# Eight-head attention inside a two-layer network: a separate pass for the row maxima, scores computed with the keys on partitions, and the normalised rows written by ScalarE

### What is the reference?

```python
x = x + L0_conv(ln(x, 1e-6))       # 8 heads of 16; each token attends to the 16 tokens of its own row
x = x + L0_ffn(ln(x, 1e-5))        # 8 experts 128 -> 512 -> 128, top 2, gelu
x = x + L1_conv(ln(x, 1e-6))       # 8 heads of 16; clamped 7 x 7 window in the 16 x 16 image
x = x + L1_ffn(ln(x, 1e-5))        # 8 experts, top 2, relu
# x: (8, 16, 16, 128) float32: 8 images of 256 tokens
# attention, in both layers:
qkv    = x @ w_qkv                               # 128 -> 3 x 8 heads x 16
scores = where(mask, q @ k.T * 16 ** -0.5, -inf)
out    = softmax(scores) @ v ; out = out @ w_proj (+ b_proj)
```

### What was edited?

In front of each image's attention, one step ahead, a maxima pass computes the scores of the high parts alone with the queries on partitions; VectorE reduces them, and the negated maxima are written into the constant tile that holds each query's mask classes. That tile is transposed (2 transposes per image) and copied to `max_t`. The scores are then computed a second time with the keys on partitions: per head and key block of 128 three matmuls with 32 rows contracted, the first of which adds both the mask and the negated maximum. ScalarE's exponential takes both key blocks of a head at once, without bias or row sum, and writes straight into `pT`. The row sums come from a column of ones in `v`, and VectorE takes their reciprocal from the output bank. The transposes of the probabilities, the copies of them and the matmuls of `keep_warm` inside the units are gone. In layer 1 the values are taken in 16 matmuls of 176 columns per image instead of 32 of 128, and their projection in 2 blocks instead of 4. The two normalised tensors are written by ScalarE as scale times x plus shift, with a shift that VectorE computes, instead of by VectorE. All projections run one step earlier, which adds a step at the start of the pipeline, and their buffers are rings of 3.

```diff
-WARM_UNIT = ((2, 1, 1, 1, 3, 3, 3, 3), (0,) * UNITS)
-ACT_COPIES = ((1, 3, 5, 7), (1, 2, 3, 5, 7))
+MAX_AT = (0, 2, 3, 5)
+STARTS = SIDE - KERNEL + 1
+RING = 3
+PT_RING = 4
 BIG = -1.0e30
 KW = (P, 11 * SIDE)
-NCH = (1, 2)
-KC = (KW[0] // NCH[0], KW[1] // NCH[1])
 K0 = ((0, P), (0, 5 * SIDE))
+QW, Q0 = KW, K0
...
+        classes, rows = np.zeros((32, 2 * P)), np.zeros((32, 2, 2 * P))
+        rows[0, 0], rows[1, 1] = 1, 1
+        if layer == 0:
+            for j in range(P // SIDE):
+                classes[2 + j] = tok % P // SIDE == j
+                rows[2 + j] = np.where(tok % P // SIDE == j, 0, BIG)[None, :]
+        else:
+            for axis, pos in enumerate((tok // SIDE, tok % SIDE)):
+                for j in range(STARTS):
+                    classes[2 + STARTS * axis + j] = np.clip(pos - KERNEL // 2, 0, SIDE - KERNEL) == j
+                    rows[2 + STARTS * axis + j] = np.where((pos >= j) & (pos < j + KERNEL), 0, BIG)[None, :]
+        parts[f"classes{layer}"] = np.tile(classes, (ROWS, 1))
+        parts[f"rows{layer}"] = np.tile(rows.reshape(32, -1), (ROWS, 1))
+        by_query = classes.T.reshape(2, P, 1, 32).transpose(1, 0, 2, 3)
+        parts[f"maxima{layer}"] = np.tile(by_query, (1, 1, ROWS, 1)).reshape(P, -1)
...
-                kw, kc, nch, late = KW[l], KC[l], NCH[l], LATE[l]
-
-                def scores(t, u):
-                    b, pair = u // 4, (u, u + 1)
-                    if u == 0:
-                        pe.wait_ge(s["qs"], t + 1)
+                kw, qw, late = KW[l], QW[l], LATE[l]
+
+                def row_group(r):
+                    return slice(32 * r, 32 * r + 32)
+
+                def maxima_scores(n, i):
+
+                    if i == 0:
+                        pe.wait_ge(s["qs"], n + 1)
+                        pe.wait_ge(s["kh"], n + 1)
+                        if n >= 1:
+                            pe.wait_ge(s["max_c"], n)
+                    if 8 * n + 2 * i > 0:
+                        pe.wait_ge(s["max"], 8 * n + 2 * i)
+                    b = i // 2
+                    keys = slice(K0[l][b], K0[l][b] + kw)
+                    for w in range(2):
+                        g = row_group(2 * (i % 2) + w)
+                        nc.tensor.matmul(bank[w][:, 0:2 * kw], classes[l][g, b * P:(b + 1) * P], mask_rows[l][g, :, keys],
+                                         start=True, stop=False, skip_group_check=True)
+                    for hg in range(2):
+                        for w in range(2):
+                            g = row_group(2 * (i % 2) + w)
+                            last = nc.tensor.matmul(bank[w][:, hg * kw:(hg + 1) * kw], qs[g, n % RING, hg, b * P:(b + 1) * P],
+                                                    kh[g, n % RING, hg, keys], start=False, stop=True, skip_group_check=True)
+                            if hg == 1:
+                                last.then_inc(s["score"], 1)
+
+                def turn_maxima(n):
+
+                    pe.wait_ge(s["max"], 8 * n + 8)
+                    for b in range(2):
+                        last = nc.tensor.transpose(bank[0][:, b * P:(b + 1) * P], maxima[l][:, b].rearrange("p r k -> p (r k)"), ident)
+                    last.then_inc(s["max_t"], 1)
+
+                def scores_t(t, i):
+
+                    if i == 0:
                         pe.wait_ge(s["kl"], t + 1)
-                    for w in pair:
-                        if 8 * t + w >= 3:
-                            pe.wait_ge(s["exp"], 8 * t + w - 2)
-                        at = bank[(8 * t + w) % 3]
-                        keep_warm(at[:, 2 * kw:512], WARM_UNIT[l][w])
-                        nc.tensor.matmul(at[:, 0:2 * kw], pen[l][:, b, :], ind[l][:, b, :], start=True, stop=False,
-                                         skip_group_check=True)
-                    for hg in range(2):
-                        for kk in (kh, kl):
-                            for w in pair:
-                                g = slice(32 * (w % 4), 32 * (w % 4) + 32)
-                                last = nc.tensor.matmul(bank[(8 * t + w) % 3][:, hg * kw:(hg + 1) * kw],
-                                                        qs[g, t % 2, hg, b * P:(b + 1) * P],
-                                                        kk[g, t % 2, hg, K0[l][b]:K0[l][b] + kw], start=False,
-                                                        stop=(kk is kl), skip_group_check=True)
-                                if hg == 1 and kk is kl:
-                                    last.then_inc(s["score"], 1)
+                        pe.wait_ge(s["max_c"], t + 1)
+                    jobs = (2 * i, 2 * i + 1)
+                    for j in jobs:
+                        if 8 * t + j >= 3:
+                            pe.wait_ge(s["exp"], 8 * t + j - 2)
+                    for c in range(2):
+                        keys, at = slice(c * P, (c + 1) * P), slice(Q0[l][c], Q0[l][c] + qw)
+                        for part in range(3):
+                            for j in jobs:
+                                hg, r = head(j)
+                                g = row_group(r)
+                                left = (mask_rows[l][g, hg, keys], kh[g, t % RING, hg, keys], kl[g, t % RING, hg, keys])[part]
+                                right = max_t[g, t % 2, at] if part == 0 else qs[g, t % RING, hg, at]
+                                last = nc.tensor.matmul(bank[2 + (8 * t + j) % 3][:, c * qw:(c + 1) * qw], left, right,
+                                                        start=(part == 0), stop=(part == 2), skip_group_check=True)
+                                if c == 1 and part == 2:
+                                    last.then_inc(s["score_t"], 1)
...
-                def probs_t(U):
-                    pe.wait_ge(s["exp"], U + 1)
-                    if U >= 2:
-                        pe.wait_ge(s["pt_odd" if U % 2 else "pt_even"], U // 2)
-                    for hg in range(2):
-                        for c in range(nch):
-                            at = (hg * nch + c) * P
-                            last = nc.tensor.transpose(bank[3 + U % 2][0:kc, at:at + P],
-                                                       probs[:, U % 2, hg, c * kc:(c + 1) * kc], ident)
-                    last.then_inc(s["prob_t"], 1)
-
-                def values(U):
-
-                    t, b = U // 8, U % 8 // 4
-                    pe.wait_ge(s["pt_even"], U // 2 + 1)
-                    pe.wait_ge(s["pt_odd"], U // 2 + 1)
-                    if U % 8 == 0:
+                def values(t, i):
+
+                    jobs = (2 * i, 2 * i + 1)
+                    pe.wait_ge(s["exp"], 8 * t + 2 * i + 2)
+                    if i == 0:
                         pe.wait_ge(s["vs"], t + 1)
                         if t >= 1:
                             pe.wait_ge(s["ocopy"], t)
-                    for hg in range(2):
-                        for c in range(nch):
-                            for w in (U, U + 1):
-                                r = w % 4
-                                dst = bank[5][32 * r:32 * r + 32, (2 * b + hg) * P:(2 * b + hg + 1) * P]
-                                last = nc.tensor.matmul(dst, v[0:kc, t % 2, b * nch + c, 4 * hg + r, :],
-                                                        pT[0:kc, w % 2, hg * nch + c, :], start=(c == 0), stop=(c == nch - 1))
-                                if hg == 1 and c == nch - 1:
-                                    last.then_inc(s["pv"], 1)
+                    for c in range(2):
+                        for j in jobs:
+                            hg, r = head(j)
+                            at = hg * 2 * P + Q0[l][c]
+                            last = nc.tensor.matmul(bank[5][row_group(r), at:at + qw], v[:, t % RING, c, j, :],
+                                                    pT[:, j % PT_RING, c * qw:(c + 1) * qw], start=(c == 0 or l == 0), stop=(c == 1 or l == 0),
+                                                    skip_group_check=True)
+                            if c == 1:
...
-                        if 0 <= 8 * t + u - 2 < 8 * IMAGES:
-                            probs_t(8 * t + u - 2)
+                        if u == 7 and E(t + 1):
+                            turn_maxima(t + 1)
                         if E(t) and u % 2 == 0:
-                            scores(t, u)
-                        if u % 2 == 0 and 0 <= 8 * t + u - 4 < 8 * IMAGES:
-                            values(8 * t + u - 4)
+                            scores_t(t, u // 2)
+                        if E(t + 1) and u in MAX_AT:
+                            maxima_scores(t + 1, MAX_AT.index(u))
+                        if u == 0 and E(t - 1):
+                            values(t - 1, 3)
+                        elif u in (2, 4, 6) and E(t):
+                            values(t, u // 2 - 1)
...
-                        if u == 3 and E(t + 1):
-                            n = t + 1
```

(154 more changed lines are left out.)

117 lines of the change are left out of this document (56 added, 61 removed).

### What does the profiler show before the change?

How to read it: one execution, slowest core, us unless ns; L and a number is a source line. 1 busy time by engine, 2 the same in 40 slices (tenths; PEclk the granted TensorE clock), 3 DMA queues, 4 the chain that set the end, 5 groups by cost and what they waited for, 6 DMA issues and landing times.

```text
span 687.5 us, 14066 instructions
## 1 busy us (share of the span) xinstructions
PE 536.7 (78%) x3928; PEld 446.7 (65%) x3928; DVE 414.6 (60%) x1603; ACT 292.5 (43%) x938; POOL 216.8 (32%) x226
## 2 busy tenths in 40 slices
PE   1879898779975299999268888869788942999990
PEld 1657777568754189998246677658577731889980
DVE  7555655563657456666667565684674574656666
ACT  1335534334530166664145454544353300666640
POOL 0550020225235334444124300050441453344440
PEclk9969859665965599999699688996785555999995
DMA  5414999980121112221504300020100011121216
GB/s 164 138 47 67 140 135 123 145 143 25 34 52 44 46 49 61 59 61 29 168 1 125 106 1 2 1 61 7 58 16 1 17 35 47 52 60 58 62 34 184
DMA packets 75167, 45.72 MB, mean 66 GB/s; under 512 B 22839, under 2 KB 68796, under 8 KB 74980
## 3 DMA queue, kind: packets, MB, share of 16 engines
q1 hardware_dynamic: 70564, 36.41, 26.8%
q0 software_dynamic: 4544, 8.54, 3.6%
HBM read 25.78 MB, written 19.96 MB: 67 GB/s over the span
## 4 chain that ended last, share of the span: by engine, by line
PE 54%; DVE 17%; DMA 9%; SPq 8%; issue 5%; POOL 3%; ACT 2%; DVEq 0%; POOLq 0%; ACTq 0%
PE bank L508 7%; PE bank L683 6%; PE bank L446 6%; SPq L312 6%; PE bank L490 5%; PE bank L470 4%; PE bank L448 4%; PE bank L672 4%; PE bank L447 4%; DMA e_raw<-L_ffn_W 3%; PE bank L685 2%; DVE xn L965 2%; PE bank L464 2%; DVE x_tokens L878 2%; DMA expert_results<-ysb,dest_i 2%
## 5 line engine op out<-in xcount | busy, mean ns | idle before, releaser
L741 ACT ACTIVATE probs<-bank,negmax 128x128 f32<-128x128 f32 (+1 forms) x256 | 96.7, 383 | 171.0 <-DVE negmax L1072 169.4
L1072 DVE TENSOR_REDUCE negmax<-bank 128x2 f32<-128x256 f32 (+1 forms) x128 | 59.1, 462 | 116.8 <-PE bank L470 116.7
L414 POOL DMA_INDIRECT routed_rows<-xn,slots x64 | 61.7, 964 | 180.2 <-DVE slots L1015 164.8
L425 POOL DMA_INDIRECT expert_results<-ysb,dest_i x78 | 76.6, 983 | 116.0 <-DVE ysb L1186 112.7
L1023 DVE TENSOR_TENSOR hTl<-bank,hTh 128x512 fp32r<-128x512 f32 x78 | 53.9, 691 | 58.3 <-ACT hTh L793 56.9
L490 PE MATMUL bank<-cst,probs 128*88 128x128 f32 (+1 forms) x384 | 80.8, 332 | 4.5 <-ACT pT L750 2.1
L683 PE MATMUL bank<-w,hTh 128*128 x312 | 82.4, 341 | 0.8 <-DVE hTl L1023 0.4
L508 PE MATMUL bank<-pT,v 88*32 88x128 f32 (+1 forms) x768 | 67.7, 323 | 7.2 <-ACT pT L750 6.9
L391 POOL TENSOR_TENSOR e_raw<-e_raw,e_row 128x512 f32<-128x512 f32 x16 | 20.5, 1278 | 157.1 <-DMA e_raw<-L_ffn_W 157.0
L685 PE MATMUL bank<-w,hTl 128*128 x312 | 69.5, 223 | 0.0
L786 ACT ACTIVATE work<-bank 128x512 f32<-128x512 f32 x78 | 46.6, 597 | 38.3 <-PE bank L448 38.2
(11 more groups left out here) (172 smaller groups left out, 1254.1 us busy)
## 6 DMA issues: line engine op xcount, KB each, us to landing
routed_rows<-blank SPq DMA_DIRECT2D x3, 2773.5 KB, 24.8
xin<-routed_rows SPq DMA_DIRECT2D x78, 64.5 KB
e_raw<-L_ffn_W SPq DMA_DIRECT2D x16, 256.0 KB
e_raw<-L_ffn_W SPq DMA_DIRECT2D x16, 224.0 KB
e_row<-L_ffn_W SPq DMA_DIRECT2D x16, 224.0 KB
e_raw<-expert_results SPq DMA_DIRECT2D x8, 256.0 KB, 4.1
work<-expert_results SPq DMA_DIRECT2D x8, 256.0 KB, 5.7
expert_results<-ysb,dest_i POOLq DMA_INDIRECT x78
```

Of the source, the lines that this page charges most:

```text
L414: nc.gpsimd.indirect_dma_start(xs_dram, bass.IndirectOffsetOnAxis(slots[:, 2 * n + b, k:k + 1], 0), xn2[:, n % 4, b, k, :], None).then_inc ...
L425: nc.gpsimd.indirect_dma_start(y_dram, bass.IndirectOffsetOnAxis(dest_i[:, p:p + 1], 0), ysb[:, p, :], None, bounds_check=last_result, oob ...
L741: last = nc.scalar.activation(probs[:, U % 2, hg, 0:kw], bank[U % 3][:, hg * kw:(hg + 1) * kw], ACT.Exp, bias=negmax[:, U % 4, hg:hg + 1], ...
L1072: nc.vector.tensor_reduce(negmax[:, U % 4, :], bank[U % 3][:, 0:2 * kw].rearrange("p (g k) -> p g k", g=2), AX.X, ALU.max, negate=True).th ...
```

### How long did it take before?

| | |
|---|---|
| median of 3 runs | 696.52 us (683.91 to 696.57) |
| the profiled execution, its span | 689.43 us, 687.5 us |
| PE busy | 536.7 us (78%), 3928 instructions |
| PEld busy | 446.7 us (65%) |
| DVE busy | 414.6 us (60%) |
| ACT busy | 292.5 us (43%) |
| POOL busy | 216.8 us (32%) |
| chain that ended last | PE 54%, DVE 17%, DMA 9%, SPq 8% |

### What happened to the run time?

The kernel now needs 4.2% more time.

The changed kernel takes 718.20 us (median of 4 runs, 708.60 to 730.64) where the kernel before takes 690.21 us in the same comparison: a ratio of 1.042, with a 95% interval of 1.021 to 1.062. It is slower. The profiled execution took 708.60 us, its span is 706.8 us against 687.5 us before.

A forecast was written before the change was run, and what follows sets the result against it. The prediction took TensorE's busy time as the bound: layer 0 -18 us, layer 1 -15 us, a guessed -15 us, and +10 us for filling and handovers, about -38 us, from 696.5 to 658 us, range 630 to 686 us.

The forecast's parts named there:

- That TensorE sets the pace: Both layers' attention: TensorE's busy time prices the change; copies, row sums and row writing leaving VectorE and ScalarE count as nothing.
- Layer 0, a net saving of 18 us: Layer 0 attention: unused matmuls -32.1 us, transposes -27.5 us, 256 more score matmuls +41.4 us; net -18 us.
- The way to the other side: Layer 0 at the lower clock for all 174 us: costs 49 us, total about 707 us; slower by over 2%: 0.07.
- Layer 1, -15 us: Layer 1 attention: transposes -46.3 us, values -12.8 us, 256 more score matmuls +44.4 us; net -15 us.
- another guessed 15 us: Half of the value projections gone and 32-row mask matmuls perhaps overlapping in pairs of row groups: together -15 us, a guess.
- Filling and handovers, +10 us: One more filling step per layer, TensorE waiting for the maxima, and tighter handovers in shorter steps: +10 us, a guess.

### Why was the prediction wrong?

The main cause of the slower time is the separate maxima pass, with the pipeline step that it needs. With the pass left out, together with VectorE's reductions, the changed kernel took 666.0 us instead of 718.2 us; that is 52 us by the medians, 49 us by the ratios and 43 us between the profiled executions. With the extra filling step taken out as well it took 650.6 us, 15.5 us less again. What is left of the change is then 37 us faster than the kernel before (687.8 us in the same comparison), and the pass and its step cost more than that.

The forecast had charged nearly the same for the pass, 20.7 + 22.2 = 43 us for its score matmuls in the two layers. What it had wrong is what the rest brings, above all in layer 0, and the filling.

- **That TensorE sets the pace, and work taken from the other engines brings nothing: right for the steps.** TensorE is busy 167 of 182 us in layer 0's steps and 149 of 175 us in layer 1's. VectorE's busy time fell by 45 us and ScalarE's by 51 us, and the time rose. With the normalised rows given back to VectorE the kernel took 710.1 us, a ratio of 1.034 to the kernel before, where the changed kernel has 1.042; the intervals, 2% to either side, are too wide to tell them apart. In the filling the engines wait for one another.
- **Layer 0, a net saving of 18 us: this step failed, because it left the work that the change does not touch at its old duration.** The steps of layer 0 went from 175.5 to 182.4 us, 25 us above the forecast. The granted clock of the stretch fell from 0.77 to 0.50, and with it the values went from 22.9 to 32.4 us (256 matmuls of the same shape) and the projections and the routing, all that is neither score, mask, value nor transpose, from 48.3 to 64.9 us: 26 us that the forecast had put at nothing. In a kernel whose mask and score matmuls contract 128 rows, which raised the clock to 0.67, the two took 26.6 and 47.6 us. The forecast's own terms for this layer were all too large, since it divided the busy time of a group by its count, and groups overlap in time. Counted from one start to the next, the unused matmuls saved 22.1 us and not 32.1, the transposes 16.9 us and not 27.5, and masks and scores added 29.9 us and not 41.4: net -9 us and not -18. TensorE's idle time fell by 10 us. Together, -9, +26 and -10 are the +7 us measured.
- **The way to the other side, that layer 0 stays at the lower clock once the unused matmuls are gone: the effect was named, its cause was wrong, and it was held to be unlikely.** The forecast's ground was that the added matmuls would fill the same place. They filled TensorE's time (167 of 182 us busy) and not its clock. The removal of the unused matmuls is not enough: taken out of the kernel before they leave the clock at 0.66 and the time at a ratio of 0.994, and put back into the changed kernel they leave it at 0.51 and cost 26 us. With all mask and score matmuls contracting 128 rows instead of 32, and nothing else changed in their count, columns or order, the clock rose to 0.67 in layer 0 and from 0.64 to 0.84 in layer 1. That this way gave 707 us, close to what was measured, is luck: its 49 us came from counting the matmuls of two windows that hold different ones, layer 0 missed the forecast by 25 us, and the filling supplied the rest.
- **That higher clock paid nothing here, because it was bought with wider matmuls.** With 128 rows a pair of score matmuls starts every 0.43 us at the lower clock, with 32 rows in two row groups every 0.21 us, and layer 0's steps took 182.7 us against 182.4: masks and scores took 28 us more, everything else 24 us less. The Trainium skill says in TensorEngine Tiling (Array Packing), section Overview, that tiles of 32 rows can work independently and speed up short contractions; the trace agrees, with a factor of two for two row groups. In TensorE: Matmul & The Clock Gate, Part 1, the Trainium skill says that the gate follows how busy TensorE has been; from 60 to 100 us of the changed kernel TensorE is busy 39.5 of 40 us at a granted clock of 0.50, so here the measurement does not bear that out for busy time as the profile counts it.
- **Layer 1, -15 us and another guessed 15 us: right in sum, in part by luck.** The steps of layer 1 went from 201.9 to 175.2 us, 26.7 us less, although the clock fell from 0.77 to 0.64 there as well. No term held by itself: counted from start to start, the transposes saved 36 us and not 46, the values 4 us and not 13, and masks and scores together added 12 us where the scores alone were put at 44; savings and costs were too large by like amounts.
- **Filling and handovers, +10 us: mis-sized.** The fillings alone grew by 15.6 and 16.4 us. A filling step was taken for a short one with a wait for the maxima. But it runs a full set of projections, the pass and eight unused matmuls (3.5 us) one after the other, with waits of 1 to 2 us between the engines, and the middle one of layer 1 takes 16.1 us without any attention proper.

Between the two profiled executions the forecast of -38 us missed by 57 us: 25 us are layer 0's steps, 22 us the filling, 3 us layer 1's steps, and 7 us the start, routing and experts, which the forecast left as they were and whose cause stays open.

### What carries over to other kernels?

A change in TensorE's mix reprices the work that it leaves alone. Look at the granted clock of the stretch, ask whether the new mix, fewer full-height matmuls and more of 32 rows, will be granted the same, and if in doubt give the whole stretch at both levels. Before dividing a group's busy time by its count, add up the busy times of all groups of the stretch: here they came to 231 us where TensorE was busy 150 us, and every price read from them was too high. A second pass over the scores has to be charged with everything in it, masks included, and with the pipeline step that it puts ahead of each layer. With 8 images a step is an eighth of the stage, so one more step of lead is a term of the sum and not a rounding.

### What did the runs show that was not expected?

- TensorE was busy 19.77 of 20 us in two windows running at a granted clock of 0.50, as in every window of 20 us of the changed kernel from 40 to 260 us. Busy time in the profile did not bring the upper level.

```profile
60.00:80.00 20.00, 19.77 (x133) 15.83 (x132) 7.09 (x29) 6.41 (x18) 0.00 (x0) 0.50 0.05 6
80.00:100.00 20.00, 19.77 (x132) 15.86 (x132) 7.08 (x29) 6.41 (x17) 0.00 (x0) 0.50 1.15 124
```

- Unused matmuls of 128 rows and 32 output columns, 17 per image, went with a clock of 0.77 instead of 0.66 in layer 0 of the kernel before, and of 0.51 instead of 0.50 in the changed one.
- Two 32-row matmuls of 128 columns in different row groups run at the same time, and the next two start 0.21 us later at the lower clock, against 0.43 us for two of 128 rows. Widening them raised the clock and took the overlap away, and in the profiled executions of this kernel the two cancelled: 182.7 and 182.4 us in layer 0, 174.0 and 175.2 us in layer 1.
